# Waiting for the residual add before a unit's first scores instead of before its products with the state

**Profile.** The page is one execution under the profiler, slowest core; times in us unless marked ns, Lnnn a source line. Parts: engine busy times, 40 slices in busy tenths (PEclk is TensorE's granted clock), DMA queues, the critical chain, the costliest instruction groups (busy, mean ns, idle before and its releaser), DMA issues. The chain is left out here.

```text
span 1160.9 us, 26806 instructions
## 1 busy us (share of the span) xinstructions
PE 1090.5 (94%) x11150; PEld 974.2 (84%) x11150; DVE 689.1 (59%) x1281; ACT 573.8 (49%) x1001; POOL 212.1 (18%) x177
## 2 busy tenths in 40 slices
PE   5897799998899999999999999999999999779998
PEld 4675588897789998898989899988889888768987
DVE  6999697771353574355475445466445357357783
ACT  4222666662454454445455544555455445246663
POOL 2326262120010101001110110021001010122230
PEclk9998899999999999999999999999999999899999
DMA  9000360003434524543642552453453344101011
GB/s 300 22 1 1 117 212 36 0 1 104 151 107 147 167 93 130 181 128 104 181 155 74 164 180 94 147 164 116 137 168 124 114 128 147 37 2 37 19 36 55
DMA packets 96320, 124.20 MB, mean 107 GB/s; under 512 B 8784, under 2 KB 86480, under 8 KB 95440
## 3 DMA queue, kind: packets, MB, share of 16 engines
q1 hardware_dynamic: 96208, 122.59, 33.0%
HBM read 79.57 MB, written 42.99 MB: 106 GB/s over the span
## 5 line engine op out<-in xcount | busy, mean ns | idle before, releaser
L972 POOL TENSOR_TENSOR ot_lo<-o_sum,ot_hi 128x512 fp32r<-128x512 f32 x64 | 82.3, 1289 | 644.6 <-ACT ot_hi L1194 642.4
L1258 DVE TENSOR_TENSOR sc_a<-bank,causal 128x512 f32<-128x512 f32 x128 | 79.6, 684 | 98.4 <-PE bank L1027 97.5
L1225 ACT COPY ut<-bank 64x512 f32<-64x512 f32 x128 | 74.2, 579 | 66.9 <-PE bank L1047 64.5
L201 PE MATMUL bank<-ln_xhi,ring_hi 128*128 128x512 f32 x256 | 102.4, 400 | 3.8 <-POOL state L962 3.3
L202 PE MATMUL bank<-ln_xlo,ring_hi 128*128 128x512 f32 x256 | 100.6, 393 | 0.0
L203 PE MATMUL bank<-ln_xhi,ring_lo 128*128 128x512 f32 x256 | 100.3, 392 | 0.0
L1258 DVE TENSOR_TENSOR ln_xn<-bank,causal 128x512 f32<-128x512 f32 x128 | 79.5, 684 | 34.3 <-PE bank L1027 34.3
L1200 ACT COPY krow<-k 128x512 f32<-128x512 f32 x64 | 36.4, 616 | 120.5 <-DMA k<-k_rows_scratch 120.5
L1269 DVE STREAM_TRANSPOSE k<-kt 128x512 f32<-128x512 f32 x64 | 43.4, 697 | 72.8 <-ACT kt L1184 72.8
L1320 DVE TENSOR_TENSOR xres<-bank,xres 128x512 f32<-128x512 f32 x32 | 22.0, 689 | 105.7 <-PE bank L1098 105.7
L1096 PE MATMUL bank<-wo_hi,ot_hi 128*128 128x256 f32 x256 | 74.9, 292 | 8.5 <-POOL ot_lo L972 8.5
(11 more groups left out here) (124 smaller groups left out, 2992.5 us busy)
## 6 DMA issues: line engine op xcount, KB each, us to landing
k_rows_scratch<-k SPq DMA_DIRECT2D x32, 512.0 KB, 4.0
k<-k_rows_scratch SPq DMA_DIRECT2D x128, 128.0 KB, 2.8
ring_hi<-wqk_hi_scratch SPq DMA_DIRECT2D x60, 256.0 KB, 3.9
ring_lo<-wqk_lo_scratch SPq DMA_DIRECT2D x60, 256.0 KB, 4.9
u_rows_scratch<-sc_a SPq DMA_DIRECT2D x30, 512.0 KB, 2.6
sc_a<-u_rows_scratch SPq DMA_DIRECT2D x120, 128.0 KB, 2.9
out_dram<-xres SPq DMA_DIRECT2D x6, 512.0 KB, 2.9
xres<-in_L_attn_a_x_dram SPq DMA_DIRECT2D x4, 512.0 KB, 7.3
```

The costliest lines, as they stand in the source:

```text
L201: nc.tensor.matmul(out, w_hi, x_hi, start=(k == 0), stop=False)
L972: nc.gpsimd.tensor_tensor(ot_lo[:, g, :, :].rearrange("p m t -> p (m t)"), o_sum[:, (j - 1) % 2, g, :], ot_hi[:, g, :, :].rearrange("p m t ...
L1225: nc.scalar.copy(ut[half(h), g, :, :].rearrange("p m t -> p (m t)"), bank[CB[x]][half(h), :])\
L1258: nc.vector.tensor_tensor(to[:, x, :, :], bank[SB[x]][:, :].rearrange("p (m t) -> p m t", m=4), causal[:, None, :].to_broadcast([P, 4, P]) ...
```

**Timings so far.**

- median of 3 runs: 1163.62 us (1162.61 to 1163.73)
- profiled execution: time, span: 1162.61 us, 1160.9 us
- granted TensorE clock, mean: 0.983
- PE busy: 1090.5 us (94%)
- PEld busy: 974.2 us (84%)
- DVE busy: 689.1 us (59%)
- ACT busy: 573.8 us (49%)
- POOL busy: 212.1 us (18%)

**Reference program.**

```python
def step(carry, qkv):
    S_K, C_QV, G = carry
    q_t, k_t, v_t = qkv
    k_C = jnp.einsum('bhk,bhkv->bhv', k_t, C_QV)
    G = G + k_t[..., :, None] * k_C[..., None, :]
    S_K = S_K + k_t[..., :, None] * k_t[..., None, :]
    C_QV = C_QV + q_t[..., :, None] * v_t[..., None, :]
    S_C = jnp.einsum('bhkj,bhjv->bhkv', S_K, C_QV)
    o_t = jnp.einsum('bhk,bhkv->bhv', q_t, S_C - G)
    return ((S_K, C_QV, G), o_t)
_, outs = jax.lax.scan(step, (S_K0, C_QV0, G0), (q, k, v))
out = outs.transpose(1, 0, 2, 3).reshape(b, t, H * DV)
return out @ W_o
...
x = x + _L0_attn_b_ref(_layernorm(x, axis=-1), ...)
```

**Modification.** The wait for `x_added` in front of the first scores, which was made only after a unit with a projection of queries and keys, is made in each unit from the third on. The second wait for the same count, in front of `by_state`, is removed. The wait for `d_added` there stays.

```diff
                 for j in range(UNITS + 1):
                     if j < UNITS:
                         n, c, hf = unit_of(j)
-                        if j > 1 and qk_set(j - 1) is not None:
+                        if j > 1:
                             pe.wait_ge(x_added, j - 1)
                         if j == 0:
                             pe.wait_ge(v_done, 4)
@@ -1161,7 +1161,6 @@
                         scores_of(j, lambda g, m, h: kt[half(h), hf * GP + g * 2 + m // 2, m % 2, c, :], pairs_ready, a_ready)
                         if j > 1:
                             pe.wait_ge(d_added, 2 * (j - 1))
-                            pe.wait_ge(x_added, j - 1)
                         by_state(j)
```

**Estimate beforehand.** TensorE was taken to set the pace in linear-attention units 0 to 31. Exposed adds of 13.9 us less 5.0 us absorbed gave 8.9 us; 1163.6 + 8.9 = 1172.5 us, range 1168.0 to 1177.5 us.

**After the run.** New time over old: 1.0072, so slower.

| | before | after |
|---|---|---|
| median | 1163.11 us (1162.18 to 1163.73, 4 runs) | 1171.52 us (1169.74 to 1174.57, 4 runs) |
| ratio after / before, 95% interval | | 1.0072 [1.0054, 1.0090] |
| profiled execution: time, span | 1162.61, 1160.9 us | 1169.48, 1167.8 us |

The change costs 8.4 us, with an interval of about 6.3 to 10.5 us (the ratio's, times 1163.11). Thirteen executions of the changed kernel are on record in all, from 1168.61 to 1174.57 us, with a median of 1171.29 us.

What follows compares the result with a forecast made beforehand.

Steps and rivals of the forecast that it cites:

- the residual add laid bare at 16 places: First scores of 16 units straight behind the output product: start 0.87 us later each, 13.9 us at most.
- what one wait for a DMA absorbs: Product with the key rows: its DMA doesn't move with the scores; with weight loads' slack, 5 us taken off.
- The term that was mis-sized: Scores behind the exposed add: add ends at 444.28, scores start at about 444.35, within the 0.87 us per unit.
- weight loads: Their small extra slack, counted with the key rows' waits in the 5 us taken off; no size of its own.
- the late wait: Removed second wait, ahead of the products with the state: long met when reached, so nothing else shortens.
- The way to end not slower, slack in all 16 units: Key transfer or another wait swallows 0.87 us in all 16 units: 1163.5 us; within 0.2% 0.05, faster 0.02.

**Why the prediction was right, and which of its terms were off.**

The prediction said 8.9 us slower, 1172.5 us with a range of 1168.0 to 1177.5; the measured median is 1171.52 us, 8.4 us slower. It took the loss to be the residual add laid bare at 16 places, less what one wait for a DMA absorbs, and the runs bear that out; the sizes of both terms were off.

**The cause of the loss is the residual add, exposed 16 times.** In 16 of the 32 units TensorE comes to the first scores straight from the output product, whose bank VectorE adds to the residual. Ahead of the change the add (0.69 us) ran under 2.06 us of first scores. With the wait early, TensorE stood still from the end of its last output matmul until 0.10 us behind the end of the add, at most of these places. The prediction had 0.87 us for each, 13.9 us in all; the trace has 0.90 us at eleven places, 1.06 us at the four behind a layer norm and 0.99 us at the last, 15.1 us. The term that was mis-sized is the restart after the add, taken as 0.07 us everywhere: it took 0.10 us at eleven places and 0.26 us behind a layer norm. There TensorE has also waits for the values and for the norm's low parts ahead of this one; whether that makes the difference wasn't tried. At the last place the restart took 0.05 us, but the add began 0.45 us and not 0.32 us behind the start of the last output matmul, which itself lasted 0.41 us and not 0.28; the granted clock was 0.50, the lower level of 1.2 GHz, from 997.0 to 999.4 us of that trace, a little behind a wait of 2.25 us for the output's low part that ended at 994.5. In two later kernels with the same wait, where the last output matmul lasted 0.28 us, this gap was 0.85 us.

That it is the add, and not the wait as such, was shown by making the work on VectorE longer: with two statistics ahead of each add, which put it off by 0.68 us, each gap grew by 0.66 us, and the kernel took 1181.91 us with the wait early and 1159.78 us with it late, where the kernel before took 1158.39 us beside them.

The Trainium skill, "VectorE: DVE Perf Modes", in the section on the TRN2 errata, gives for an fp32 add of two tensors (N + 151)/0.96 ns, 691 ns for 512 columns. The trace agrees: the median of the 32 adds is 692 ns, before and after.

**Part was absorbed by the wait for the key rows.** The prediction took off 5.0 us for the product of masked scores and key rows, which in some units waits for key rows that come by DMA. Their transfer starts before the boundary between two units and doesn't move with the scores, so a unit that waited for it lost less by starting late: at one such place the scores started 3.84 us behind the issue of the first hop before and 4.72 us after. In the traces the distance from first scores to the product with the key rows is 5.56 us in a unit that doesn't wait, and the excess over it, summed over units 2 to 31, fell from 7.5 to 0.7 us, by 6.8 us. Gap and absorption together give 15.1 - 6.8 = 8.3 us, and the stretch of the trace that holds all moved waits took 8.39 us longer. Both terms were small, the gaps by 1.2 us and the absorption by 1.8 us; that the errors cancelled to 0.5 us was luck. At most 5.1 us of the absorption can be what the prediction reasoned from, the smaller of 0.90 us and each excess at the moved places, and that agrees with its 5.0 (in which about 0.5 us stood for weight loads without a row to show it; the places with a moved wait had 5.8 us of excess for 5.2 us of idle time). Another 1.5 us are waits in units 8, 24 and 28, where no wait was moved and which didn't wait in the trace after. The distance from the first hop's issue to the scores changed there by about 0.1 us at most, while the way of the key rows from that issue to the end of their copy was shorter by 0.6, 2.1 and 0.8 us. Units 8 and 24 didn't wait in the kernel before with the longer add either, so such waits come and go without the change; whether the change also helped the transfer there, no run separates.

With the key rows taken from the transposed tile and not through DRAM, in both kernels, the change cost 1162.06 - 1147.89 = 14.2 us (about 10 to 17 us by the ratios' intervals), with gaps of 15.0 us in the trace. This shows the absorption from the other side: without these waits nearly the whole sum of the gaps is paid.

**Nothing came back for the late wait,** the one ahead of the products with the state. The prediction gave it nothing, since the add had long ended when TensorE came to it. With the early wait added and the late one kept, the kernel took 10.4 us more than the kernel before in the same group, with gaps of 15.0 us in all and no idle time ahead of the products with the state.

**The way to end not slower, slack in all 16 units, didn't come about.** In units 6, 14, 22, 30 and 31 the product with the key rows waited neither before nor after, and there the gap was paid in full. With the wait early in only these five, their gaps sum to 5.2 us in the trace and the time rose by 3.6 us by the medians, 4.5 us by the ratio (2.7 to 6.5). The time alone hardly tells this from an equal share of 0.53 us for each moved wait, 2.6 us; the trace does.

The Trainium skill, "Trainium Architecture — The Big Picture", in its section on what this means for kernel authors, says that the engines are independent processors, and that a matmul on TensorE doesn't block a copy on VectorE unless a semaphore is put between them. Here it is TensorE that could be held up. The traces agree with the independence: VectorE did the same 32 adds of 0.69 us in both kernels, and only the place of the wait for its semaphore made 16 of them visible.

**What to carry to other kernels.**

Put the wait for a shared buffer directly ahead of the first instruction that overwrites it, with independent work of the same engine between the last writer and the wait: here 2.06 us of scores hid an add of 0.69 us, and even one that took 0.68 us more. To price a moved wait, take the time from the end of the last matmul ahead of it to the end of what is waited for, at each place where nothing lies between, add the restart (0.05 to 0.26 us here), and take off what the next wait in the same unit already stands idle for, at most the gap itself. That second term belongs to a transfer and can be smaller at another time: it was 7.5 us in one trace with the late wait and 3.8 us in another. Count it unit by unit and don't lean on it.

**What the runs showed of the hardware.**

The time that the key rows take through DRAM differs between groups of runs made at different times, and the kernel's time with it. The median from issue to landing of the first hop, from SBUF, the memory beside the engines, to DRAM, was 4.0 us in the first trace of the kernel before, which took 1163.1 us, and 3.7 us in the kernel before with the longer add, which took 1159.8 us though it does more. In the trace of the changed kernel it was 3.9 us, in the three other later traces with this hop 3.5 to 3.6 us. What differed between the groups is open; all these kernels move the same 124.20 MB. The DMA issues of the two (KB each, median us from issue to landing), in that order:

```profile
k_rows_scratch<-k SPq DMA_DIRECT2D x32, 512.0 KB, 4.0
```

```profile
k_rows_scratch<-k SPq DMA_DIRECT2D x32, 512.0 KB, 3.7
```

The excess at the product with the key rows in units 2 to 31 was 7.5 us in the first and 3.8 us in the second.

Taking the key rows off DRAM cut what a kernel moves from 124.20 to 90.63 MB, and the other transfers of the stage changed unequally. The loads of the weights' low parts took a median of 4.4 to 4.9 us in the kernels with key rows through DRAM and 3.5 us without them; the kernel before and the same without key rows through DRAM, in that order:

```profile
ring_lo<-wqk_lo_scratch SPq DMA_DIRECT2D x60, 256.0 KB, 4.9
```

```profile
ring_lo<-wqk_lo_scratch SPq DMA_DIRECT2D x60, 256.0 KB, 3.5
```

The u rows' first hop took 2.6 us either way. The Trainium skill, "DMA: Bandwidth & Descriptors", in its section on latency, says that the access latency of the memory grows with its load and makes up most of a transfer's fixed cost. The weights' landing fits that, the u rows' doesn't show it, and a wait behind the key rows' transfers would fit as well; no run here separates the two.

Two batch-norm statistics of 256 columns in a row delayed the add behind them by 0.68 us, though a single one lasts 0.42 us on average in that trace: the two together cover 0.76 us.
